# A post-norm decoder layer with routed experts on one core: the first expert blocks go between the last steps of the attention stream

**Profiler page.** The page is one execution under the profiler, slowest core; times in us unless marked ns, Lnnn a source line. Parts: engine busy times, 40 slices in busy tenths (PEclk is TensorE's granted clock), DMA queues, the critical chain, the costliest instruction groups (busy, mean ns, idle before and its releaser), DMA issues.

```text
span 1327.5 us, 45807 instructions
## 1 busy us (share of the span) xinstructions
PE 1051.5 (79%) x17634; PEld 740.4 (56%) x17634; DVE 949.9 (72%) x2479; ACT 779.7 (59%) x1735; POOL 937.2 (71%) x881
## 2 busy tenths in 40 slices
PE   5888888888888988888888889852599999999340
PEld 2554545554555555555555555542499999998010
DVE  4776777677677778888898888854266666665885
ACT  2233332367888887778777787420366666665365
POOL 3677777676666666777777776887477667666698
PEclk9987888778899999988888999755699999999555
DMA  5454322221222322222322222111222223222453
GB/s 157 116 164 121 100 78 66 65 58 43 67 81 79 85 71 71 75 71 75 83 75 61 68 57 73 53 38 44 61 82 83 82 81 86 81 82 60 133 151 96
DMA packets 132181, 108.61 MB, mean 82 GB/s; under 512 B 19563, under 2 KB 122476, under 8 KB 131932
## 3 DMA queue, kind: packets, MB, share of 16 engines
q1 hardware_dynamic: 123548, 88.29, 24.2%
q0 software_dynamic: 8416, 17.38, 4.1%
HBM read 41.58 MB, written 26.75 MB: 51 GB/s over the span
## 4 chain that ended last, share of the span: by engine, by line
POOL 29%; PE 26%; issue 20%; ACT 11%; DVE 8%; DMA 5%; SPq 1%; DVEq 1%; POOLq 0%; ACTq 0%
POOL Plo L763 11%; PE bank L1105 7%; PE bank L1114 7%; ACT Kz L685 6%; DMA xrow<-block_rows 4%; POOL block_rows L781 4%; POOL rstd L772 3%; PE bank L551 2%; POOL mrs L1257 2%; ACT P L724 2%; POOL xs L788 2%; DVE mx L811 1%; POOL t L1263 1%; POOL OT L791 1%; PE bank L447 1%
## 5 line engine op out<-in xcount | busy, mean ns | idle before, releaser
L763 POOL TENSOR_TENSOR Plo<-P 128x1024 f16<-128x1024 f32 x192 | 363.8, 1895 | 215.2 <-ACT P L724 129.9
L1155 POOL DMA_INDIRECT expert_rows<-yo,ix x135 | 191.2, 1416 | 95.5 <-DVE ix L1149 60.2
L1128 ACT ACTIVATE G<-bank,we 128x128 f32<-128x128 f32 x540 | 154.1, 368 | 81.8 <-PE bank L1105 81.1
L514 PE MATMUL bank<-Vh,P 64*128 64x17 f16 (+1 forms) x3072 | 141.2, 170 | 60.7 <-POOL Plo L763 59.2
L514 PEld LDWEIGHTS bank<-Vh,P 64*128 64x128 bf16 x3072 | 123.1, 94 | 103.8 <-POOL Plo L763 46.7
L685 ACT ACTIVATE Kz<-kh,col 128x512 f16<-128x512 f16 x256 | 163.2, 716 | 0.1
L811 DVE TENSOR_REDUCE mx<-bank 128x16 f16<-128x1024 f32 x128 | 156.6, 1223 | 6.0 <-PE bank L469 4.7
L781 POOL DMA_INDIRECT block_rows<-xs,slots x128 | 130.7, 1021 | 36.0 <-issue 33.3
L1137 DVE COPY we<-wx 128x1156 f32 x135 | 103.0, 763 | 63.4 <-issue 61.6
L1105 PE MATMUL bank<-hTb,we 128*128 128x128 f32 x1080 | 145.4, 278 | 0.0
L1114 PE MATMUL bank<-we,G 128*128 128x128 f32 x1080 | 143.8, 276 | 1.0 <-ACT G L1128 1.0
(11 more groups left out here) (155 smaller groups left out, 2205.5 us busy)
## 6 DMA issues: line engine op xcount, KB each, us to landing
Qz<-qh SPq DMA_DIRECT2D x192, 64.0 KB, 2.0
Kst<-kh SPq DMA_DIRECT2D x192, 64.0 KB
xrow<-block_rows SPq DMA_DIRECT2D x135, 65.0 KB
y_t<-expert_rows SPq DMA_DIRECT2D x16, 512.0 KB, 4.1
Qz<-ql SPq DMA_DIRECT2D x96, 64.0 KB, 2.0
Kst<-kl SPq DMA_DIRECT2D x96, 64.0 KB
xT<-xt SPq DMA_DIRECT2D x16, 256.0 KB, 2.8
xs<-x SPq DMA_DIRECT2D x16, 256.0 KB, 3.9
```

The costliest lines, as they stand in the source:

```text
L514: pe.matmul(o, up[rows_b, cs], Vh[g % 3][rows_b, t, c, 0:nv], start=True, stop=False)
L763: pool.tensor_tensor(Plo[n % 2][:, :], P32[n % 2][:, :], upper(n), ALU.subtract).then_inc(f_Pl.of(n), 1)
L1128: i = act.activation(G[b][:, c, :], bank[:, 2 + p, c * P:(c + 1) * P], ACT.Gelu_apprx_tanh, bias=we[b][:, B1 + c:B1 + c + 1])
L1155: pool.indirect_dma_start(ydst[:, :], bass.IndirectOffsetOnAxis(ix2[s % 4][:, :], 0), yo[s % 4][:, :], None).then_inc(b_sc.of(s), 16)
```

**Starting point.**

- median of 3 runs: 1328.49 us (1324.86 to 1334.8)
- the profiled execution: 1328.78 us, span 1327.5 us
- busy: PE, DVE, ACT, POOL: 1051.5 (79%), 949.9 (72%), 779.7 (59%), 937.2 (71%) us
- chain that ended last: POOL 29%, PE 26%, issue 20%, ACT 11%, DVE 8%, DMA 5%
- first expert block on PE: 943.37 us

**Task.**

```python
x = layernorm(x + retention(x))          # decay mask, norm, gate, Wo
x = layernorm(x + cross_attention(x, ctx))
h = layernorm(x + causal_attention(x)) * g1 + b1
probs = softmax(h @ wg)                  # 8 experts
topv, topi = top_k(probs, 2); topv = topv / topv.sum(-1)
y = sum over the 2 chosen: topv * (gelu(h @ w1[e] + bb1[e]) @ w2[e] + bb2[e])   # 128 -> 512 -> 128
out = layernorm(layernorm-affine(h + y, g2, b2) + x)
```

**Patch.** The stream is cut at slot 203, behind the sums of the last tile. The remaining 19 slots (`behind`) are put between expert blocks, one before every third block, up to block 54. An early table, made at slot 199 from the counts of the first ten groups, gives 73 full blocks; what these don't cover, and the rows of the other groups, go into a late table for 62 blocks, which stands at block 57. The barrier becomes a drain behind the last slot, on which only the loads of x2 and the combining phase wait. The loads of x2 begin at block 61, the shares of the two experts are computed behind the experts, and two buffers of the combining phase reuse tiles of the attention. In the retention groups the copies of the results out of PSUM go from VectorE to ScalarE, and VectorE's decay product goes ahead of its low terms.

Left out of the diff: the allocations of tiles, and steps of the late table that are those of the table before.

```diff
@@ -231,13 +234,9 @@
     f_rd, f_O = count("f_rd"), count("f_O")
-    def barrier():
-        for e in (pe, dve, act, sp):
+    def done_with_attention():
+        for e in (pe, dve, act, pool):
             e.drain().then_inc(s_bar, 1)
-        for e in (pe, dve, act, pool, sp):
-            e.wait_ge(s_bar, 4)
@@ -744,6 +743,8 @@
             act_first(g, k)
         if NG * GT <= s - LT < TILES:
             act_weights(s - LT)
+        if 0 <= s - LT - 1 < NG * GT and (s - LT - 1) % 2:
+            results(act, s - LT - 1)
         if k == 2 and begun(g) and kind(g) != "ret":
             act_key_blocks(g, range(0, 4))
         if k == 3 and begun(g) and kind(g) != "ret":
@@ -836,14 +837,14 @@
                           bank[:, T_BANK:T_BANK + 2, :].rearrange("p r (h k) -> p (r h) k", k=S),
                           decay.unsqueeze(1).broadcast_to([P, H, S]), ALU.mult).then_inc(f_P.of(n), 1)
-    def dve_results(n):
+    def results(engine, n):
         g, pair = n // GT, n // 2
         pv = bank[:, PV_BANK:PV_BANK + 2, :].rearrange("p b (t c e) -> p b t c e", t=2, e=32)
         rd = rden[pair % 2]
-        dve.wait_ge(*f_OT(g - 2))
-        dve.wait_ge(*f_PV(n))
-        if kind(g) != "ret":
+        engine.wait_ge(*f_OT(g - 2))
+        engine.wait_ge(*f_PV(n))
+        if engine is dve:
             m = pair - 2 * NG
             dve.reciprocal(rd[:, :, :, :], pv[:, :, :, :, 2 * DH]).then_inc(f_rd.of(m), 1)
             dve.wait_ge(*f_rd(m))
@@ -854,8 +855,8 @@
                 half = slice(64 * i2, 64 * i2 + 64)
                 o = ov[64 * b:64 * b + 64, :, :, i2, :]
                 a = pv[half, b, :, :, i2 * DH:(i2 + 1) * DH]
-                if kind(g) == "ret":
-                    i = dve.tensor_copy(o, a)
+                if engine is act:
+                    i = act.copy(o, a)
                 else:
                     i = dve.tensor_tensor(o, a, rd[half, b, :, :].unsqueeze(3).broadcast_to([64, 2, 8, DH]), ALU.mult)
         i.then_inc(f_O.of(pair), 1)
@@ -945,14 +946,14 @@
             dve_residual(g - 4)
         if NG * GT <= s - LS < TILES:
             dve_maxima(s - LS)
+        if 0 <= s - LT < NG * GT:
+            dve_decayed(s - LT)
         if k == 3 and begun(g):
             dve_low(g, f_qh, l_Q(g - 2), ql, qh, {"ret": "a_bq", "cross": "x_bq", "self": "k_zero"}[kind(g)], f_ql)
         if k == 2 and begun(g):
             dve_low(g, f_kh, l_K(g - 2), kl, kh, {"ret": "a_bk", "cross": "x_bk", "self": "k_zero"}[kind(g)], f_kl)
-        if 0 <= s - LT < NG * GT:
-            dve_decayed(s - LT)
-        if 0 <= s - LT - 1 < TILES and (s - LT - 1) % 2:
-            dve_results(s - LT - 1)
+        if NG * GT <= s - LT - 1 < TILES and (s - LT - 1) % 2:
+            results(dve, s - LT - 1)
         if k == 2 and begun(g - 3) and kind(g - 3) == "ret":
             dve.wait_ge(*f_O(2 * (g - 3) + 1))
             dve_scalars(0, g - 3, O[(g - 3) % 2])
@@ -978,59 +979,123 @@
+    EARLY = 10
+    EARLY_BLOCKS = 8 * EARLY - (E_N - 1)
+    LATE_BLOCKS = NBLK - EARLY_BLOCKS
+    s_table, s_table_pe = sems("s_table", 2), sems("s_table_pe", 2)
+    TABLE_DONE = (11, 14)
+    def pe_early_table():
+        done, ready = s_table_pe[0], s_table[0]
+        pe.wait_ge(*f_max(2 * NG * GT - 1))
+        pe.wait_ge(s_choice, 3 + CHOICE * EARLY)
+        pe.matmul(bank[0:E_N, 0, 0:1], chosen[EARLY % 2][:, 2 * GT, :], onesb[:, 0:1], start=True, stop=True).then_inc(done, 1)
+        pe.wait_ge(ready, 4)
+        pe.matmul(bank[0:E_N, 1, 0:1], tri[0:E_N, 0:E_N], n_blocks[:, :], start=True, stop=True).then_inc(done, 1)
+        pe.wait_ge(ready, 9)
+        here = past[:, 0:EARLY_BLOCKS]
+        pe.matmul(bank[:, 0, 0:EARLY_BLOCKS], ones8[:, :], here, start=True, stop=True)
+        pe.matmul(bank[0:1, 1, 0:EARLY_BLOCKS], ones8[0:1, 0:1], rows_at[:, 0:EARLY_BLOCKS], start=True, stop=False)
+        pe.matmul(bank[0:1, 1, 0:EARLY_BLOCKS], step[:, :], here, start=False, stop=True).then_inc(done, 1)
+    def dve_early_table():
+        done, ready = s_table[0], s_table_pe[0]
+        dve.wait_ge(ready, 1)
+        dve.tensor_copy(cnt[:, :], bank[0:E_N, 0, 0:1]).then_inc(done, 1)
+        dve.wait_ge(done, 1)
+        dve.tensor_scalar(above[:, :], cnt[:, :], float(1 - P), None, ALU.add).then_inc(done, 1)
+        dve.wait_ge(done, 2)
+        dve.tensor_scalar(fuller[:, :], steps128[0:E_N, :], above[:, :], None, ALU.is_lt).then_inc(done, 1)
+        dve.wait_ge(done, 3)
+        dve.tensor_reduce(n_blocks[:, :], fuller[:, :], AX_X, ALU.add).then_inc(done, 1)
+        dve.wait_ge(ready, 2)
+        dve.tensor_scalar(room[:, :], bank[0:E_N, 1, 0:1], -1.0, float(EARLY_BLOCKS), ALU.mult, ALU.add).then_inc(done, 1)
+        dve.wait_ge(done, 5)
+        dve.scalar_tensor_tensor(out=taken[:, :], in0=room[:, :], scalar=0.0, in1=n_blocks[:, :], op0=ALU.max,
+                                 op1=ALU.min).then_inc(done, 1)
+        dve.wait_ge(done, 6)
+        dve.tensor_tensor(end_block[:, :], bank[0:E_N, 1, 0:1], taken[:, :], ALU.add).then_inc(done, 1)
+        dve.tensor_scalar(step[:, :], taken[:, :], -float(P), float(REGION * P), ALU.mult, ALU.add).then_inc(done, 1)
+        dve.wait_ge(done, 8)
+        dve.tensor_scalar(past[:, :], blocks_row[0:E_N, :], end_block[:, :], None, ALU.is_ge).then_inc(done, 1)
+        dve.wait_ge(ready, 3)
+        dve.tensor_copy(row_of[:, 0:EARLY_BLOCKS], bank[0:1, 1, 0:EARLY_BLOCKS]).then_inc(done, 1)
+        dve.tensor_copy(expert_of[:, 0:EARLY_BLOCKS], bank[:, 0, 0:EARLY_BLOCKS])
+        dve.tensor_scalar(code[:, 0:EARLY_BLOCKS], bank[:, 0, 0:EARLY_BLOCKS], -1.0, float(E_N), ALU.mult,
+                          ALU.add).then_inc(done, 1)
+    def pe_late_table():
+        done, ready = s_table_pe[1], s_table[1]
         pe.wait_ge(s_choice, 3 + CHOICE * NG)
...
+        pe.wait_ge(*f_slots(NG - 1))
+        pe.wait_ge(*f_r(GROUPS - 1))
+        pe.matmul(bankB[0:E_N, 0:1], chosen[NG % 2][:, 2 * GT, :], onesb[:, 0:1], start=True, stop=True).then_inc(done, 1)
...
+        pe.matmul(bankA[:, 0:LATE_BLOCKS], ones8[:, :], past[:, 0:LATE_BLOCKS], start=True, stop=True)
+        o = bankB[0:1, 0:LATE_BLOCKS]
+        pe.matmul(o, ones8[0:1, 0:1], rows_at[:, 0:LATE_BLOCKS], start=True, stop=False)
+        pe.matmul(o, step[:, :], past[:, 0:LATE_BLOCKS], start=False, stop=False)
+        pe.matmul(o, offset[:, :], begun_at[:, 0:LATE_BLOCKS], start=False, stop=False)
+        pe.matmul(o, less[:, :], past[:, 1:LATE_BLOCKS + 1], start=False, stop=True).then_inc(done, 1)
...
+    def dve_late_table():
+        done, ready = s_table[1], s_table_pe[1]
...
+        dve.tensor_tensor(room[:, :], n_blocks[:, :], taken[:, :], ALU.subtract).then_inc(done, 1)
...
+        dve.tensor_scalar(offset[:, :], taken[:, :], float(P), None, ALU.mult).then_inc(done, 1)
+        dve.wait_ge(done, 7)
+        dve.wait_ge(ready, 2)
+        dve.tensor_copy(begin_block[:, :], bankA[0:E_N, 0:1]).then_inc(done, 1)
+        dve.wait_ge(done, 8)
+        dve.tensor_tensor(end_block[:, :], begin_block[:, :], room[:, :], ALU.add).then_inc(done, 1)
+        dve.tensor_scalar(begun_at[:, :], blocks_row[0:E_N, :], begin_block[:, :], None, ALU.is_ge).then_inc(done, 1)
+        dve.wait_ge(done, 10)
+        dve.tensor_scalar(past[:, :], blocks_row[0:E_N, :], end_block[:, :], None, ALU.is_ge).then_inc(done, 1)
+        dve.wait_ge(ready, 3)
+        dve.tensor_copy(row_of[:, EARLY_BLOCKS:], bankB[0:1, 0:LATE_BLOCKS]).then_inc(done, 1)
+        dve.tensor_scalar(expert_of[:, EARLY_BLOCKS:], bankA[:, 0:LATE_BLOCKS], float(E_N - 1), None, ALU.min).then_inc(done, 1)
+        dve.tensor_scalar(code[:, EARLY_BLOCKS:], bankA[:, 0:LATE_BLOCKS], -1.0, float(E_N), ALU.mult, ALU.add).then_inc(done, 1)
+    BEHIND = TILES + LT + 1
+    TABLE_SLOT = TILES + LS + 2
     def attention():
-        for s in range(END):
+        for s in range(BEHIND):
             sp_slot(s)
             pe_slot(s)
             act_slot(s)
             pool_slot(s)
             dve_slot(s)
-        for i in range(NG - 4, NG):
-            sp.wait_ge(*l_x2(i))
-        pe_tables()
-        dve_tables()
-        barrier()
+            if s == TABLE_SLOT:
+                pe_early_table()
+                dve_early_table()
+    def behind(s):
+        pe_slot(s)
+        act_slot(s)
+        pool_slot(s)
+        dve_slot(s)
...
@@ -1069,23 +1143,32 @@
             dve.tensor_tensor(wb[:, :], wa[:, :], e12[:, :], ALU.mult).then_inc(s_dve, 1)
             dve.wait_ge(s_dve, 4)
-        dve_shares()
-        act_shares()
-        pool.memset(mh8[:, :], -0.5).then_inc(s_set, 1)
-        sp.wait_ge(s_table, 10)
-        for i in range(NG - 2, NG):
+        pe.wait_ge(*f_P(TILES - 1))
+        pe.wait_ge(*f_O(TILES // 2 - 1))
+        pe.wait_ge(s_table[0], TABLE_DONE[0])
+        for e in (sp, act, dve):
+            e.wait_ge(*f_T(TILES - 1))
+            if e is not act:
+                e.wait_ge(s_table[0], TABLE_DONE[0])
+        for i in range(EARLY - 2, EARLY):
```

(99 more changed lines are left out.)

**Estimate beforehand.** Prediction: TensorE nearly idle behind the last sums; with the experts started there, GpSimd limits the first 57 blocks. 1328 - 14 (experts) - 13 (retention groups) + 1 (shares) = 1302 us, range 1277 to 1326.

**Effect.** The edit saved 2.6% of the run time.

The changed kernel takes 1296.18 us (median of 4 runs, 1293.33 to 1305.35), the kernel before, run beside it, 1329.62 us. The ratio is 0.9736 with a 95% interval of 0.9699 to 0.9773: 2.6% faster, about 33 us less. The profiled execution spans 1293.4 us, against 1327.5 before.

A forecast was written before the change was run, and what follows sets the result against it.

The forecast's parts named there:

- GpSimd's term: Among the first 57 blocks, 38 dispatches (48 us) and two rescales (4 us) make GpSimd the limit: 151 to 167 us against 115.
- The start of the experts: Behind the last sums of the attention stream: first expert block starts 56 us ahead, the early table's 5 us already taken off.
- What the early blocks give back: First 57 blocks, sharing GpSimd with the moved dispatches, give back 36 to 52 us, taken as 42; experts gain 14 us net.
- The late table: Second table, between expert blocks: stands 16 blocks before its first use; no cost was put on it.
- The retention groups: Result copies to ScalarE, decay product ahead of low terms: about 13 of TensorE's 23 us waiting for Plo and O come back.
- The shares behind the experts: Shares of the two experts, now computed behind the expert blocks, cost about 1 us.
- The way to the other side: TensorE at its lower clock: first 40 blocks about 4 us each, not 2.8; 48 us higher, near 1350; slower 0.14.

**Why the prediction was right, and where its terms were off.**

I forecast 1302 us (1277 to 1326) and faster; it is 1296.18, against 1329.62 before. The direction and the two sources of the gain were right; that the sum came so close is partly luck, since GpSimd's term was put too high by about what the late table, put at nothing, cost. The main cause has two parts, and the runs don't tell which is the larger. First, the experts no longer wait out the tail of the stream: from the last subtraction to the first block it is 4.65 us instead of 68.30, and the blocks, which now share GpSimd with the dispatches, give 43.8 of these 63.7 us back. With this part alone the kernel took 1319.33 us, a ratio to the kernel before of 0.9914 (0.9876 to 0.9951). Second, the retention groups end earlier; with that part alone it took 1319.00 us, a ratio of 0.9868 (0.9830 to 0.9905). The kernel before took 1331.64 us beside both.

**The start of the experts: 56 us forecast, 63.7 measured.** I took 61 us for the tail and 5 us off for the early table, which stands in the stream. The table's chain did take from 847.9 to 854.7 us, but the stream hardly felt it: the subtractions on either side of it are 6.84 us apart, and at the same tile before 6.17. The 4.65 us from the last subtraction to the first block are 4.6 to 4.7 in the profiles of all five kernels that have the cut.

**What the early blocks give back: 42 us forecast, 43.8 measured, and the agreement is luck.** That GpSimd becomes the limit was right. Between the 1st and the 54th scatter its indirect DMAs follow each other at 0.30 us, the piece takes 138.5 us instead of 109.0, and with 40 more dispatches put between the blocks these took 34.3 us longer. So GpSimd accounts for 29.5 us of the 43.8. I had sized it at 36 to 52 (the upper sum comes to 168 us and not 167, which makes it 53), from scatters of 1.43 us; between dispatches a scatter took 1.07 and a dispatch 1.24. What I put too high here and what I left out for the late table cancel.

**The late table: nothing forecast, 11.9 us measured in its place.** I argued that the second table, for the last 62 blocks, stands 16 blocks before its first use. That is so, but TensorE and VectorE run it in order between two blocks, and SyncE stops loading blocks until all four engines have drained. Three blocks, from the 54th to the 57th scatter, took 17.6 us instead of 5.7, at a granted clock of 0.61 instead of 1.00. With SyncE's wait put four blocks later, and without GpSimd's drain, they took 9.5; without the drain alone 14.1. Neither shortened the kernel by an amount that the runs resolve (ratios 0.9733 and 0.9732 to the kernel before, against 0.9736).

**The retention groups: 13 us forecast, 14.3 in the pair of profiles, 13 to 23 by the runs with this part alone; the wait was another.** I named TensorE's waits for Plo (15.9 us) and for O (7.0 us) and expected 13 of both back. The wait for O went, as forecast; the wait for Plo stayed at 15.5 us. What lets the first gain through stands on VectorE: it waited 38.7 us (in 220 us) for ScalarE's kh to form a low term, with the decay product behind it in program order. With the copies moved alone that wait stays (42.4 us), and what TensorE gains on O it loses on Plo (23.9 us): it idles 44.8 us between the first and the last decay product, as before (43.6). With the product also ahead of the low terms the wait for kh is gone, and TensorE idles 37 to 38 us in five kernels. So I had the right lines of the diff and read the wrong row for them, and the idle time that came back is about 6 us. In the pair of before and after this stretch is 15.3 us shorter; the other 9.6 us are less busy time of TensorE, at a granted clock of 0.87 against 0.84. With the same retention code at 0.84, in the kernel with dispatches doubled, the stretch is 9.9 us shorter than before. So it is partly the clock of one execution that brings 14.3 so near to 13. The ten runs with this part alone have a mean granted clock of 0.860, the 25 of the kernel before beside them 0.854; whether the edits raise it isn't shown.

**The shares behind the experts: 1 us forecast, nothing measured.** From the last scatter to the end it is 103.1 us before and 103.2 after; the shares run while the last scatter and the first load of the last phase are under way.

**The way to the other side, TensorE at the lower of its two clocks for 40 blocks and a time near 1350 us, didn't come about.** Its granted clock is 0.91 to 1.00 from 880 to 1000 us, with 15 to 19 of each 20 us busy. For longer it was low only in the first blocks, up to about 880 us (0.67), and around 1030 us behind the stop for the late table (0.74 from 1020 to 1040 us).

Open is how far the two parts depend on each other. Their ratios multiply to 0.978, the whole has 0.9736 with an interval of 0.9699 to 0.9773; with the intervals of the two parts that is no contradiction to a plain sum.

**What to carry to other kernels.**

When work of a thin tail is put between the steps of the next stage, ask which engine both of them need, and price the overlap by that engine's sum: here 30 of the 64 us gained went back, since both issue indirect DMAs on GpSimd. In a kernel whose engines run in program order, look for an instruction that waits long on another engine with urgent work queued behind it; moving the urgent one ahead, together with copies that went to another engine, was worth about as much here as the whole re-staging. A table or a barrier in the middle of a pipeline can have a price even 16 blocks ahead of its use: 11.9 us in the profile here, though no run shows what taking it out is worth. And before a difference of two profiles is put down to an edit, compare the granted clock of the same stretch in both.

**What the runs showed of the hardware.**

An indirect DMA's issue on GpSimd takes longer when it overlaps one of VectorE's copies. In the kernel before, 130 of 135 scatters run while VectorE copies a block's weights (128x1156 f32, 0.76 us), and these take 1.43 us on average; the other five take 0.97. In the changed kernel 127 of the 175 issues from 865 us on overlap such a copy and take 1.35 us, and the 48 others 0.96, none longer. A scatter between dispatches, 1.07 us on average, lies between the two: 23 of the first 53 fall on a copy there, and before all 53 did. The Trainium skill, "SBUF — State Buffer", section "Who interferes with whom", says that VectorE and GpSimd share one pair of SBUF ports as an exclusive lock, which a copy in a two-port mode holds for its whole length. The traces agree in kind, with 0.4 to 0.5 us more for an overlapped issue; which mode these copies run in no run shows.

GpSimd's drain behind indirect DMAs is long: it stands in its queue for 10.8 us in the changed kernel, where ScalarE's takes 1.07 us and VectorE's 0.50, and ends 6.9 us after the end of the last scatter's issue. With the retention edits undone that is 6.9 us too, with the dispatches doubled 2.6. What it waits for isn't shown.

The same stream code ended its last subtraction between 860.8 and 878.0 us in four single profiles (the changed kernel, and those without the drain, with doubled dispatches and with the later wait). That is TensorE's clock: its busy time up to there is 731 to 733 us in the two with a mean granted clock of 0.89 and 747 to 750 us in the two with 0.87, while its idle time is 126 to 131 us in all four. So a difference of ten us in one pair of traces says little about the stream; the pieces between marks close to each other were steady to a few us.
